# Mixing products over both halves of the weights at once, in four PSUM banks instead of two

**Profile.** The page is one execution under the profiler, slowest core; times in us unless marked ns, Lnnn a source line. Parts: engine busy times, 40 slices in busy tenths (PEclk is TensorE's granted clock), DMA queues, the critical chain, the costliest instruction groups (busy, mean ns, idle before and its releaser), DMA issues.

```text
span 2415.8 us, 32916 instructions
## 1 busy us (share of the span) xinstructions
PE 2384.7 (99%) x11706; PEld 1979.7 (82%) x11706; DVE 1724.8 (71%) x2766; ACT 1323.9 (55%) x3273; POOL 243.7 (10%) x272
## 2 busy tenths in 40 slices
PE   9999999999999999999999999999999999999998
PEld 6887888888788888888788888888888888888877
DVE  5767878687846868677845777777864686868682
ACT  4245656566625656566724656565743565656560
POOL 0101010101111000010011101010011101010101
PEclk9999999999999999999999999999999999999999
DMA  6774434341542242423433242423243242424250
GB/s 237 269 261 178 166 137 148 139 151 60 192 148 81 88 140 82 140 78 121 154 137 113 71 157 71 157 70 122 96 168 140 71 154 73 144 84 135 72 195 35
DMA packets 88438, 316.15 MB, mean 131 GB/s; under 512 B 12716, under 2 KB 13228, under 8 KB 87124
## 3 DMA queue, kind: packets, MB, share of 16 engines
q1 hardware_dynamic: 70292, 247.14, 29.7%
q10 hardware_dynamic: 10944, 37.54, 4.2%
q0 software_dynamic: 7040, 29.36, 3.4%
HBM read 282.54 MB, written 31.46 MB: 130 GB/s over the span
## 4 chain that ended last, share of the span: by engine, by line
PE 93%; DVE 3%; DMA 1%; ACT 1%; issue 1%; ACTq 0%; POOL 0%; POOLq 0%; DVEq 0%
PE main L997 78%; PE pv_bank L1191 3%; PE qt_bank L1156 3%; PE s_bank L1172 2%; PE s_bank L1173 2%; PE pt_bank L1180 1%; PE pt_bank L997 1%; DMA t_scratch<-sums 1%; DVE ring L1470 1%; PE s_bank L997 1%; PE qt_bank L997 1%; DVE act_lo L1470 0%; DVE acc L1473 0%; DMA raw<-in_wq 0%; ACT ring L1202 0%
## 5 line engine op out<-in xcount | busy, mean ns | idle before, releaser
L997 PE MATMUL main<-ring,act_hi 128*128 128x512 f32 x3584 | 1147.4, 401 | 0.0
L997 PEld LDWEIGHTS main<-ring,act_hi 128*128 128x128 f32 x3584 | 640.6, 189 | 110.7
L997 PE MATMUL main<-ring,act_lo 128*128 128x512 f32 x1792 | 701.6, 391 | 0.0
L997 PE MATMUL main<-ring,lefts 128*128 128x512 f32 x2688 | 625.5, 391 | 0.0
L1470 DVE TENSOR_TENSOR ring<-raw,ring 128x1024 fp32r<-128x1024 f32 x448 | 556.7, 1244 | 62.3 <-ACT ring L1202 60.6
L997 PEld LDWEIGHTS main<-ring,lefts 128*128 128x128 f32 x2688 | 501.4, 188 | 102.9
L1202 ACT ACTIVATE ring<-raw 128x1024 fp32r<-128x1024 f32 x448 | 471.7, 1056 | 178.2 <-PE main L997 173.7
L997 PEld LDWEIGHTS main<-ring,act_lo 128*128 128x128 f32 x1792 | 336.3, 188 | 74.3
L1791 POOL TENSOR_TENSOR rstd<-mean,half 128x4 f32<-128x4 f32 (+1 forms) x192 | 173.5, 904 | 1619.0 <-DVE mean L1580 1619.0
L1356 ACT ACTIVATE prob<-score,peak 128x64 f32<-128x64 f32 x512 | 136.7, 338 | 168.7 <-DVE peak L1635 168.7
L1328 ACT ACTIVATE sq<-main 128x128 f32<-128x128 f32 x640 | 168.1, 277 | 69.8 <-PE main L997 67.5
(11 more groups left out here) (143 smaller groups left out, 2354.9 us busy)
## 6 DMA issues: line engine op xcount, KB each, us to landing
raw<-in_wq SPq DMA_DIRECT2D x128, 512.0 KB, 4.2
raw<-t_scratch SPq DMA_DIRECT2D x128, 512.0 KB, 3.2
raw<-in_wo SPq DMA_DIRECT2D x96, 512.0 KB, 3.2
raw<-in_wkv SPq DMA_DIRECT2D x64, 512.0 KB, 4.0
sums<-in_wo ACTq DMA_DIRECT2D x32, 512.0 KB, 7.8
t_scratch<-sums ACTq DMA_DIRECT2D x32, 512.0 KB, 4.7
raw<-f_scratch SPq DMA_DIRECT2D x32, 512.0 KB, 4.5
acc<-in_x POOLq DMA_DIRECT2D x16, 512.0 KB, 3.6
```

The lines of the kernel that those rows point to most:

```text
L997: mm = eng.matmul(bank, a, b, start=start and n == 0 and m == 0, stop=stop and n == len(terms) - 1 and m == 2, skip_group_check=further)
```

**Timings so far.**

| what | value |
|---|---|
| time, median of 3 runs | 2419.23 us (2417.26 to 2420.95) |
| profiled execution | 2417.6 us, span 2415.8 us |
| granted TensorE clock | 0.997 |
| TensorE (PE) busy | 2384.7 us, 99% |
| VectorE (DVE) busy | 1724.8 us, 71% |
| ScalarE (ACT) busy | 1323.9 us, 55% |
| chain that ended last | PE 93%, DVE 3%, DMA 1%, ACT 1% |

**Computes.**

```python
def _L0_cond_ref(x, weights, condition):
    W = weights[condition]                       # (32, 64, 64), float32
    return jnp.einsum('bct,bcd->bdt', x, W)      # x: (32, 64, 1024)

x = x + _L0_attn_ref(_L0_cond_ref(x, L0_cond_weights, itok_B_0_15), L0_attn_Wq, L0_attn_Wk, L0_attn_Wv, L0_attn_Wo, ...)
x = x + _L0_ffn_ref(_L0_cond2_ref(x, ...), ...)
```

**Modification.** A bank takes two pieces of 128 rows of the result instead of four, and holds for each 256 columns: the products with the weights' upper half and those with their lower half side by side. The upper half of the tokens is multiplied with both halves of the weights in one product of 256 columns; the lower half of the tokens with the weights' upper half is added into the first 128 columns. The banks are `qt`, `s`, `pt` and `pv`. For each bank ScalarE copies the upper half (`a_hi`) out of the first part, VectorE subtracts it from that part (`a_rest`), and then adds the second part (`a_lo`).

```diff
+MIX_BANKS = "qt", "s", "pt", "pv"
...
     def mix(self, blk, t):
-        for i, bank in enumerate(("qt", "s")):
+        for i, bank in enumerate(MIX_BANKS):
             self.fill(bank, "mix_mm", (blk, t, i), "a_lo")
             self.bank[bank] = "a_lo", ("mix", blk, t, i)
             self.act("mix", blk, t, i)
-        self.mixed = self.x_left[t % 2] = "mix_mm", (blk, t, 1)
+        self.mixed = self.x_left[t % 2] = "mix_mm", (blk, t, len(MIX_BANKS) - 1)
...
         self.add("a_hi", of, blk, t, i)
+        if of == "mix":
+            self.add("a_rest", of, blk, t, i)
         self.add("a_lo", of, blk, t, i)
...
-        mixw_hi = sb("mixw_hi", [P, TILES, P], F32R)
-        mixw_lo = sb("mixw_lo", [P, TILES, P], F32R)
+        mixw = sb("mixw", [P, TILES, 2, P], F32R)
...
+        mixw_hi, mixw_lo = mixw[:, :, 0, :], mixw[:, :, 1, :]
...
+        mix_banks = [bank[:, :].rearrange("p (k s n) -> p k s n", k=2, s=2) for bank in (qt_bank, s_bank, pt_bank)]
+        mix_banks.append(pv_bank[:, :, :].rearrange("p k (s n) -> p k s n", s=2))
...
+        def mixed_out(t, i):
+            rows = slice(2 * i, 2 * i + 2)
             return act_hi[:, rows, tile(t)], act_lo[:, rows, tile(t)]
...
             def act_here(of, blk, t):
-                w.wait_ge("a_hi", of, blk, t, 1)
-                w.wait_ge("a_lo", of, blk, t, 1)
+                last = (len(MIX_BANKS) if of == "mix" else len(act_banks)) - 1
+                w.wait_ge("a_hi", of, blk, t, last)
+                w.wait_ge("a_lo", of, blk, t, last)
...
                     xh, xl = x_halves(t)
-                    for j in range(4):
-                        cols = tile(4 * i + j)
-                        mm = products(act_banks[i][:, tile(j)], [(xh[:, cols], xl[:, cols], mixw_hi[:, t, :], mixw_lo[:, t, :])],
-                                      True, True)
+                    for j in range(2):
+                        cols = tile(2 * i + j)
+                        eng.matmul(mix_banks[i][:, j, :, :].rearrange("p s n -> p (s n)"), xh[:, cols],
+                                   mixw[:, t, :, :].rearrange("p s n -> p (s n)"), start=True, stop=False)
+                        mm = eng.matmul(mix_banks[i][:, j, 0, :], xl[:, cols], mixw[:, t, 0, :], start=False, stop=True)
                     mm.then_inc(done["mix_mm"], 1)
...
-                    copy(act_out(t, i)[0], act_banks[i][:, :].rearrange("p (k n) -> p k n", k=4), "a_hi")
+                    if of == "mix":
+                        copy(mixed_out(t, i)[0], mix_banks[i][:, :, 0, :], "a_hi")
+                    else:
+                        copy(act_out(t, i)[0], act_banks[i][:, :].rearrange("p (k n) -> p k n", k=4), "a_hi")
...
+                elif stage == "a_rest":
+                    of, blk, t, i = key
+                    ah, al = mixed_out(t, i)
+                    low(al, mix_banks[i][:, :, 0, :], ah, stage, *key, of="a_hi")
                 elif stage == "a_lo":
                     of, blk, t, i = key
-                    ah, al = act_out(t, i)
-                    low(al, act_banks[i][:, :].rearrange("p (k n) -> p k n", k=4), ah, stage, *key)
+                    if of == "mix":
+                        al = mixed_out(t, i)[1]
+                        w.wait_ge("a_rest", *key)
+                        add(al, mix_banks[i][:, :, 1, :], f32(al), stage)
+                    else:
+                        ah, al = act_out(t, i)
+                        low(al, act_banks[i][:, :].rearrange("p (k n) -> p k n", k=4), ah, stage, *key)
```

More of the change, by code:

```diff
@@ L484, in left_factors @@
         if pair == 0:
-            self.kept_before[blk, pair] = "mix_mm", (blk, tiles_of(blk)[3], 1)
+            self.kept_before[blk, pair] = "mix_mm", (blk, tiles_of(blk)[3], len(MIX_BANKS) - 1)
         elif pair == 3:
@@ L929, in act_out @@
             return act_hi[:, rows, tile(t)], act_lo[:, rows, tile(t)]
+        def mixed_out(t, i):
+            rows = slice(2 * i, 2 * i + 2)
+            return act_hi[:, rows, tile(t)], act_lo[:, rows, tile(t)]
         block = ctx.enter_context(nc.Block())
@@ L1285, in _ @@
                         w.wait_ge(mixed, *of)
-                    copy(mixw_hi[:, :, :], mixw_raw[:, :, :], "mixw_hi")
+                    copy(mixw_hi, mixw_raw[:, :, :], "mixw_hi")
                 elif stage == "x_hi":
@@ L1392, in _ @@
                             w.wait_ge(f"t_store{i}", *ROUND_BEFORE[pair])
-                    w.wait_ge("mix_mm", blk, tiles_of(blk)[2], 1)
+                    w.wait_ge("mix_mm", blk, tiles_of(blk)[2], len(MIX_BANKS) - 1)
                     copy(lefts[:, left_slot(k), 0, :, :, :], quads[:, LEFT[factor], :, :, :], "op_hi")
@@ L1561, in _ @@
                     blk, = key
-                    low(mixw_lo[:, :, :], mixw_raw[:, :, :], mixw_hi[:, :, :], stage, blk)
+                    low(mixw_lo, mixw_raw[:, :, :], mixw_hi, stage, blk)
                 elif stage == "x_lo":
```

**Forecast.** TensorE, busy 99% of the span, was taken to bound the kernel. From 2419.2 us, 12.8 saved over 16 tiles and 2.5 added back for setup and small waits gave 2408.9 us, between 2404.0 and 2416.0 us.

**After the run.** New time over old: 0.9983, so close to no change.

The changed kernel takes 2415.22 us (median of 14 runs, 2412.30 to 2419.15); the kernel before took 2419.72 us (14 runs beside it, 2417.26 to 2422.48). The ratio is 0.9983, with a 95% interval from 0.9975 to 0.9991: 4.5 us faster, where 10.8 were forecast.

What follows compares the result with a forecast made beforehand.

Steps and rivals of the forecast that it cites:

- the price of a product: In each tile's mix on TensorE: 0.119 us per 256-column product, 0.110 per 128-column one, so 1.83 us a tile, 0.80 less.
- VectorE just in time in the steady blocks: In the steady blocks, VectorE's last lower half comes 4.4 us after a tile's first product, due at 4.6 us.
- 2.5 us for the setup and for small waits: In the setup, VectorE's dense queue may make the first tiles late; 2.5 us taken off for these and small waits.
- the banks are free: At each mix the four banks are free when it comes, and ScalarE's four copies follow the products without a queue.
- all of the saving on the path: Over 16 tiles TensorE's saving is 12.8 us, all of it on the path.

**Why the prediction came out at less than half of the saving.**

**The main cause.** The first block's four mixes stand where VectorE, and behind it ScalarE's and the transfers' work for `sums`, sets the pace, and not TensorE. There the change lengthens VectorE's work, which is on the path, and shortens TensorE's, which isn't. With the old form put back in the first block alone, and the new one kept in the other three, the kernel took 2410.06 us against 2419.35 before, a saving of 9.3 us; the full change saved 4.5 (2415.22 against 2419.72). So the first block turns a hoped-for gain of 3 us into a loss of about 5. The trace says the same: over the first block the changed kernel fell 5.0 us further behind the kernel before, 2.6 us up to the first key norm, 2.0 us up to the second, in a stretch at half clock, and 0.4 us after it.

**Right: the price of a product.** The forecast took 0.119 us for a product of 256 columns and 0.110 us for one of 128, and so 0.80 us less for each tile. In a steady block the tile's products went from 2.63 to 1.79 us, and the time fell by 0.78 us for each of the twelve tiles there. Each product has its own weight load, and the distance between starts hardly grows from 128 to 256 columns, but does to 512 (three products in 0.68 us, 0.227 us each). The Trainium skill, page "TensorE: Matmul & The Clock Gate", section "LDWEIGHTS (loading the stationary operand)", gives the load's time in nanoseconds as the columns divided by 1.2, which makes an estimate of 107 ns for 128 columns; the trace's 0.110 us for a product with its load agrees with a floor of that size.

**Right: VectorE just in time in the steady blocks.** The forecast had the last lower half 4.4 us after a tile's first product, due at 4.6 (two quarters of 1.45 us are 2.9 and not 2.8, so 4.7 by its own figures). It came after 4.3 us in the tile looked at, TensorE did not wait for it, and the 9.4 us that the twelve tiles brought in the changed kernel's trace leave no room for such waits. But the margin is small, and in two of the other kernels it was overrun: once TensorE waited 1.69 us for a bank that VectorE freed late, once 0.57 us for a tile's last lower half, and the same twelve tiles brought 7.0 and 7.3 us in those two traces.

**Wrong: 2.5 us for the setup and for small waits.** This is the term that failed. The forecast took 2.5 us off for tiles that VectorE's dense queue in the setup makes late, and for small waits. The place was right, but the size was a guess and was not added up from the rows. The saving of 16 tiles, 12.5 us at 0.78 us each, came down to 4.5, so 8 us were to be taken off: the first block's 3.1 us that did not come, and its loss of 5. The part up to the first key norm could have been added up: per tile VectorE's queue is held for 3.17 us instead of 1.20 (two operations of 512 columns, 0.60 us from start to start), and three tiles of it stand ahead of the first key norm, which is 5.9 us more. In the kernel before VectorE was idle there for 0.66 and 2.44 us, which leaves 2.8 us. The norm's mean moved from 151.57 to 155.66 us, of which 1.48 us were there before the first mix: 2.6 us. With as much VectorE work added to the kernel before, and TensorE's products left alone, the time rose from 2419.35 to 2425.95 us.

**Wrong in the first block: the banks are free.** The forecast had the four banks free when a mix comes. In the first block's third mix TensorE waited 0.48 us for the first bank and then for each of the others, as VectorE was still reading the tile before out of them: the 16 products took 2.88 us and not 1.79, more than the 24 of the kernel before (2.63 us).

**Wrong: all of the saving on the path.** The forecast took all 16 tiles' saving on TensorE as time saved, as TensorE is busy 99% of the span. That is an average. With VectorE's additions left out of the first block (its other work there about as long as before) the kernel took 2412.37 us, and 2407 would have been the full saving. In its trace the first block yielded 0.65 us of 3.1, though with the additions out VectorE was no longer late: the time TensorE saves there it spends in waits for norms, which stand in their queues behind transfers. One wait of 0.73 us was behind an operation that had waited 1.35 us for loaded weights. A norm is held by whatever stands ahead of it: in the changed kernel the first key norm's mean began at 155.66 us, right behind eight mix operations, though ScalarE's sums for it ended at 153.4 us. The same page of the Trainium skill, section "Architectural detail: the array is 16× 32×32, not 1× 128×128", calls ScalarE's and VectorE's queues strictly first in, first out; the trace agrees.

**The clock: part of the loss, but filling the waits gives nothing back in the end.** In the changed kernel's trace TensorE's clock was granted at half, 1.2 GHz, for 6.8 us around the end of an idle of 3.50 us (it fell 1.5 us before the idle ended) and for 3.4 us after one of 2.86 us, 4.4 us of work lost in sum. The lag grew by 2.0 us over the first stretch and by 0.3 us over the second. With ten products that serve no result put into each of these two waits both stretches went, and the lag grew by only 0.1 us in place of the 2.0; but the kernel took 2415.57 us against 2419.99, a saving no larger than the changed kernel's: it waited 4.09 us at the first query norm, where ScalarE had been held 7.66 us by transfers, and 6.8 us at half clock stood there. Both kernels with such a filling ahead of the fourth step had ScalarE held for 7.7 or 7.8 us there, the same kernels without it 5.1 and 4.7 us; what makes the hold longer is not shown.

**Open.** In the changed kernel's trace, 1.48 us of lag are there before the first mix, from a stretch of half clock at 23 to 34 us that lasts 10.2 us instead of 6.8, where both kernels do the same work. It was long in two of the seven traces (the changed kernel's and the one without the additions) and 6.8 us long in five, the kernel before among these, and nothing here says what sets it, or in how many of the executions without a trace it was long. Without the additions the kernel took 2412.37 us, with the old form in the first block 2410.06. In their traces both gained 0.6 us in the first block, and the first was 1.6 us further behind already ahead of the first mix; that this is the whole difference of the medians is not shown, and a price of four banks in place of two was not measured by itself.

**What to carry to other kernels.**

Ask of each place where a change acts which engine sets the pace there: a kernel whose TensorE is busy 99% of the span can still have a first block that VectorE and the transfers pace, and moving work from TensorE to VectorE then costs in that block part of what it gains in the others, here 5 of 9.3 us. Where one form is used in several stages, it can be chosen for each: here the old form in the first block and the new in the rest took 2410.06 us, against 2415.22 for the new form everywhere. Read a dense queue's price as the start-to-start time of all that is added ahead of the next operation that another engine waits for.

**What the runs showed of the hardware.**

A product of 256 columns costs TensorE almost what one of 128 does when each has its own weight load (0.119 against 0.110 us from start to start), so a pair of 256 and 128 columns stood 0.23 us apart from the next pair. TensorE's clock fell to 1.2 GHz 2.0 us into an idle of 3.50 us and stayed there for 6.8 us. After an idle of 2.86 us it fell too, 1.2 us into the work that followed, but not after one of 2.87 us at the same step of the kernel before with more VectorE work, nor after one of 2.69 us in the kernel before. And a queue that issues transfers holds its engine's other work: ScalarE's next copy waited 7.66 us behind loads that had to wait for stores to land.
